# Biases carried in row 127 of relative weights, a hidden tile without an fp32 copy, and gate work moved into the first expert slot

**Profile.** The page is one execution under the profiler, slowest core; times in us unless marked ns, Lnnn a source line. Parts: engine busy times, 40 slices in busy tenths (PEclk is TensorE's granted clock), DMA queues, the critical chain, the costliest instruction groups (busy, mean ns, idle before and its releaser), DMA issues.

```text
span 565.3 us, 13673 instructions
## 1 busy us (share of the span) xinstructions
PE 513.6 (91%) x5115; PEld 400.5 (71%) x5115; DVE 419.6 (74%) x1191; ACT 424.2 (75%) x787; POOL 205.9 (36%) x496
## 2 busy tenths in 40 slices
PE   6967978997999899998999799989999899989996
PEld 5857965785688567875788578866787578756775
DVE  5766577788786968777776878686877786778675
ACT  1575549877786689677976798668967797679894
POOL 6028320287048800882068503880088100000000
PEclk8798797999999999999999999999999999999999
DMA  7810000100020001000020002000100000000000
GB/s 220 240 47 1 11 0 1 43 2 1 10 63 1 2 12 43 20 3 10 6 57 1 10 3 63 1 3 10 43 20 2 11 1 20 2 1 2 20 1 20
DMA packets 25201, 14.53 MB, mean 26 GB/s; under 512 B 9608, under 2 KB 23216, under 8 KB 25136
## 3 DMA queue, kind: packets, MB, share of 16 engines
q1 hardware_dynamic: 24784, 13.52, 9.2%
q10 hardware_dynamic: 352, 0.15, 0.1%
HBM read 10.65 MB, written 3.02 MB: 24 GB/s over the span
## 4 chain that ended last, share of the span: by engine, by line
PE 72%; DVE 15%; ACT 7%; issue 4%; DMA 1%; DVEq 0%; ACTq 0%
PE bank L1433 23%; PE bank L1420 22%; DVE hp L1077 6%; PE bank L1300 3%; ACT hp L618 3%; ACT w1f L614 2%; PE bank L1320 2%; PE bank L1338 2%; PE bank L1410 2%; PE bank L1241 1%; PE bank L1214 1%; PE bank L1341 1%; PE bank L1259 1%; PE bank L1322 1%; PE bank L1330 1%
## 5 line engine op out<-in xcount | busy, mean ns | idle before, releaser
L1077 DVE TENSOR_TENSOR hp<-w1f,hp 128x512 f16<-128x512 f32 x256 | 179.0, 699 | 90.1 <-ACT hp L618 89.4
L1420 PEld LDWEIGHTS bank<-w2p,hp 128*128 128x128 f16 x3072 | 192.4, 98 | 71.3 <-issue 10.7
L614 ACT ACTIVATE w1f<-bank,b1s 128x512 f32<-128x512 f32 x256 | 177.6, 694 | 66.1 <-PE bank L1433 59.9
L1420 PE MATMUL bank<-w2p,hp 128*128 128x128 f16 x3072 | 213.5, 219 | 8.1 <-DVE x_all L1058 8.1
L1433 PE MATMUL bank<-xp,w1p 128*128 128x512 f16 x768 | 209.6, 382 | 5.2 <-ACT hp L618 5.1
L618 ACT ACTIVATE hp<-bank,b1s 128x512 f16<-128x512 f32 x256 | 177.0, 691 | 0.0
L1433 PEld LDWEIGHTS bank<-xp,w1p 128*128 128x128 f16 x768 | 67.8, 98 | 43.4 <-ACT hp L618 6.5
L437 POOL TENSOR_TENSOR Yb<-Yb,Yt 128x120 f32<-128x120 f32 (+14 forms) x210 | 85.0, 405 | 16.5
L1058 DVE SCALAR_TENSOR_TENSOR x_all<-bank,gates,x_all 128x128 f32<-128x128 f32 x256 | 87.5, 344 | 3.5 <-PE bank L1420 1.8
L435 POOL TENSOR_TENSOR Yt<-Zb,Yb 128x120 f32<-128x120 f32 (+14 forms) x210 | 83.1, 396 | 16.5
L409 POOL TENSOR_TENSOR x_all<-Qs,x_all 128x512 f32<-128x512 f32 x6 | 7.7, 1282 | 158.2 <-ACT Qs L516 158.2
(11 more groups left out here) (210 smaller groups left out, 574.5 us busy)
## 6 DMA issues: line engine op xcount, KB each, us to landing
Zb<-lt_blocks SPq DMA_DIRECT2D x7, 512.0 KB, 4.4
x_all<-in_L_attn_out_dram SPq DMA_DIRECT2D x4, 512.0 KB, 5.6
w1f<-in_L_ffn_W_dram SPq DMA_DIRECT2D x1, 2048.0 KB, 10.7
w2f<-in_L_ffn_W_dram SPq DMA_DIRECT2D x8, 256.0 KB, 6.9
out_dram<-x_all SPq DMA_DIRECT2D x8, 256.0 KB, 2.3
lt_blocks<-LT SPq DMA_DIRECT2D x28, 16.0 KB, 1.5
x_blocks<-Yb SPq DMA_DIRECT2D x7, 64.0 KB, 1.5
XTD<-x_blocks SPq DMA_DIRECT2D x28, 16.0 KB, 1.7
```

Source lines behind the costliest of these rows:

```text
L614: act.activation(hf[u % 2], bank[UP[u % 2]][:, :], ACT.Relu, bias=b1s[:, e, c:c + 1], scale=H_SCALE).then_inc(m["hf"], 1)
L1077: dve.tensor_tensor(hp[e % 2][:, 1, c, :], hf[u % 2], hp[e % 2][:, 0, c, :], ALU.subtract).then_inc(m["hlo"], 1)
L1420: ins = pe.matmul(tl(DOWN[e % 2])[:, i, :], hp[e % 2][:, a, c, i * P:(i + 1) * P], w2p[:, w, e, c, :], start=(c == 0 and j == 0), stop=(c ...
```

**Timings so far.**

| | us |
|---|---|
| time, median of 3 runs | 566.28 (564.53 to 566.79) |
| time of the profiled execution | 566.99 |
| its span in the profile | 565.3 |
| TensorE busy | 513.6 (91%) |
| VectorE busy | 419.6 (74%) |
| ScalarE busy | 424.2 (75%) |
| GpSimd busy | 205.9 (36%) |

**Task.**

```python
x = x + attn(layernorm(x))          # per sequence: keys, decays, inverse of I - M, scan over chunks
z = layernorm(x)
probs = softmax(z @ Wr + br)        # 8 experts
gate = probs * keep                 # smallest set of experts that reaches 0.8
h = relu(einsum('bth,ehf->betf', z, W1) + b1[None, :, None, :])   # 128 -> 512
y = einsum('betf,efh->beth', h, W2) + b2[None, :, None, :]
x = x + einsum('bte,beth->bth', gate, y)
```

**Modification.** It has four parts.

1. Biases. Row 127 of W1 and Wr is subtracted from the other rows (W1 on GpSimd, from a copy that a DMA spreads over all partitions; Wr on VectorE), row 127 is replaced by the bias, and row 127 of the normalized tokens is a constant. The activation of a hidden tile then needs no bias and no scale. The fp32 copy is gone: VectorE makes the low part straight from the PSUM bank, and TensorE waits for VectorE before it writes the bank again.
2. The scaling of the normalized tokens goes from VectorE to ScalarE.
3. Key reading, turning and gate products of chunks 2 and 3 (the last 256 tokens of each sequence) go from the gaps of the inversion into slot 0, and their gates are a third part made inside slot 0.
4. The squares of the weights are placed otherwise among the levels of the inversion; both use one scratch area.

```diff
-        for (wrf[:, :], Wr), (br_bc[:, :], row(br).to_broadcast([P, E])) ...
+        (wrf[0:LAST, :], Wr[0:LAST, :]), (wrf[LAST:P, :], row(br)), (wr_last[:, :], Wr[LAST:P, :].to_broadcast([P, E]))
...
+            for lo, hi in ((0, 1), (1, 2), (2, 5), (5, E)):
+                sp.dma_start(w1_last[:, LAST_AT[lo]:LAST_AT[lo] + hi - lo, :],
+                             W1[lo:hi, LAST:P, :].rearrange("e a f -> a e f").to_broadcast([P, hi - lo, F])).then_inc(last_landed, 16)
...
+            def base_weights(e):
+                pool.tensor_tensor(w1f[0:LAST, e, :], w1f[0:LAST, e, :], w1_last[0:LAST, LAST_AT[e], :],
+                                   ALU.subtract).then_inc(w1_based, 1)
+            pool.wait_ge(last_landed, 16 * 4)
+            pool.wait_ge(w_squares, 1)
+            for e in range(2):
+                base_weights(e)
             solve(0, 1)
-            pool.wait_ge(rkT_sb, N * H)
+            pool.wait_ge(w_squares, PIECES)
+            for e in range(2, E):
+                base_weights(e)
+            pool.wait_ge(rkT_sb, 2 * H)
...
             # ScalarE, router preparation
+                if u == 4:
+                    act.wait_ge(m["cols"], done(n, h))
+                    for i in range(TILES):
+                        last = act.activation(xn[h][:, i, :], xg(n, h)[:, i, :], ACT.Identity, scale=mr_["r"][:, i:i + 1],
+                                              bias=mr_["nm"][:, i:i + 1])
+                    last.then_inc(m["xn"], 1)
...
             # ScalarE, slot
-                    act.wait_ge(m["hlo"], done(n, h, UNITS, u))
-                    act.activation(hf[u % 2], bank[UP[u % 2]][:, :], ACT.Relu, bias=b1s[:, e, c:c + 1],
-                                   scale=H_SCALE).then_inc(m["hf"], 1)
...
-                    act.activation(hp[e % 2][:, 0, c, :], bank[UP[u % 2]][:, :], ACT.Relu,
-                                   bias=b1s[:, e, c:c + 1], scale=H_SCALE).then_inc(m["hhi"], 1)
+                    act.activation(hp[e % 2][:, 0, c, :], bank[UP[u % 2]][:, :], ACT.Relu).then_inc(m["hhi"], 1)
+                    if before is None:
+                        if u == 0:
+                            decays_exp(1)
+                        if u in READ_AT:
+                            read_keys(*READ_AT[u])
+                        if u in KEEP_AT:
+                            keep_rkT(*KEEP_AT[u])
+                        if u == GATES_EXP:
+                            gates_exp(2)
+                        if u == DECAYS:
+                            decays_exp(2)
...
             # VectorE, router preparation
-                    for i in range(TILES):
-                        last = dve.tensor_scalar(xn[h][:, i, :], xg(n, h)[:, i, :], mmv[:, i, 0:1], mr_["r"][:, i:i + 1],
-                                                 ALU.subtract, ALU.mult)
-                    last.then_inc(m["xn"], 1)
+                    dve.scalar_tensor_tensor(r["nm"], mmv[:, :, 0], -1.0, r["r"], ALU.mult, ALU.mult).then_inc(m["cols"], 1)
...
             # VectorE, slot
-                    dve.wait_ge(m["hf"], done(n, h, UNITS, u))
-                    dve.wait_ge(m["hhi"], 2 + done(n, h, UNITS, u))
-                    dve.tensor_tensor(hp[e % 2][:, 1, c, :], hf[u % 2], hp[e % 2][:, 0, c, :],
-                                      ALU.subtract).then_inc(m["hlo"], 1)
+                    dve.wait_ge(m["hhi"], done(n, h, UNITS, u))
+                    dve.scalar_tensor_tensor(hp[e % 2][:, 1, c, :], bank[UP[u % 2]][:, :], 0.0, hp[e % 2][:, 0, c, :],
+                                             ALU.max, ALU.subtract).then_inc(m["hlo"], 1)
...
             # VectorE, gaps of the inversion
-                if (k, part) == (3, 0):
-                    read_keys(2, 0)
-                if (k, part) == (3, 1):
-                    read_keys(2, 1)
-                if (k, part) == (4, 0):
-                    read_keys(3, 0)
-                if (k, part) == (4, 1):
-                    weight_bounds()
+                if (k, part) == (2, 1):
                     lengths(1)
                 if (k, part) == (5, 0):
-                    read_keys(3, 1)
+                    weight_bounds()
+                if (k, part) == (5, 1):
                     weight_tops()
-                if (k, part) == (5, 1):
+                if (k, part) == (6, 0):
                     weight_scales()
-                if (k, part) == (6, 0):
                     weight_small()
...
             # TensorE, slot
-                    pe.wait_ge(m["hhi"], done(n, h, UNITS, u))
+                    pe.wait_ge(m["hlo"], done(n, h, UNITS, u))
...
+                    if before is None:
+                        if u in TURN_AT:
+                            if u == 2:
+                                pe.wait_ge(m["lg"], 1)
+                            turn_rk(*TURN_AT[u])
+                        if u in ALPHA_AT:
+                            if u == 8:
+                                pe.wait_ge(rkT_sb, N * H)
+                            for group in ALPHA_AT[u]:
+                                alpha_beta(*group)
+                        if u == 12:
+                            pe.wait_ge(exp_in, 6)
+                        if u == SUMS:
+                            pe.wait_ge(m["acc0"], 1)
+                            decay_sums(2)
+                        if u == 27:
+                            pe.wait_ge(exp_out, 15)
...
             # TensorE, gaps of the inversion
-                if (k, part) == (4, 0):
-                    turn_rk(2, 0)
+                if (k, part) == (4, 1):
                     alpha_beta(1, 0)
-                if (k, part) == (4, 1):
-                    turn_rk(2, 1)
+                if (k, part) == (5, 1):
+                    weight_tops()
                     alpha_beta(1, 1)
-                if (k, part) == (5, 0):
-                    alpha_beta(2, 0)
-                    weight_tops()
-                if (k, part) == (5, 1):
-                    turn_rk(3, 0)
+                if (k, part) == (6, 0):
                     weight_spread()
-                if (k, part) == (6, 0):
-                    turn_rk(3, 1)
-                    alpha_beta(2, 1)
-                if (k, part) == (6, 1):
-                    alpha_beta(3, 0)
...
             # ScalarE, prologue
-            pieces(2, 3)
+            pieces(2)
             for h in range(H):
                 read_keys(1, h)
-            pieces(4)
             att_xt(0, 0, ATT_FIRST[0], 2)
-            pieces(5)
-            keep_rkT(1, 0)
-            keep_rkT(1, 1)
+            pieces(3)
+            last_row()
+            for h in range(H):
+                keep_rkT(1, h)
             att_xt(0, 0, ATT_FIRST[0], 3)
+            pieces(4, 5)
+            att_xt(0, 0, ATT_FIRST[0], 4)
             pieces(6, 7)
-            keep_rkT(2, 0)
-            keep_rkT(2, 1)
-            att_xt(0, 0, ATT_FIRST[0], 4)
+            att_xt(0, 0, ATT_FIRST[0], 5)
```

More of the change, by code:

```diff
@@ L33 @@
 TOP_P = 0.8
-X_SCALE = 16.0
-H_SCALE = 2.0 ** -6
+X_SCALE = 2.0
+LAST = P - 1
 FAR = 1e30
@@ L134, in preln_layer @@
         w2words = w2f[:, :, :, :].rearrange("p e c d -> p (e c d)")
-        squares = (w2p[:, :, :, :, :].rearrange("p a e c d -> p (a e c d)").bitcast(F32),
-                   w1p[:, :, :, :].rearrange("p a e f -> p (a e f)").bitcast(F32))
-        hf = [w1f[:, i, :] for i in range(2)]
+        squares = w2p[:, :, :, :, :].rearrange("p a e c d -> p (a e c d)").bitcast(F32)
+        w1_last = w1p[:, :, :, :].rearrange("p a e f -> p (a e f)").bitcast(F32).rearrange("p (s f) -> p s f", f=F)
+        LAST_AT = (0, 4, 1, 2, 3, 5, 6, 7)
         hp = [sb(f"hp{i}", [P, 2, FB, TILES * P], F16) for i in range(2)]
@@ L151, in preln_layer @@
         mmv = sb("mmv", [P, TILES, 2])
-        mr_ = {k: sb("m_" + k, [P, TILES]) for k in ("ve", "r", "q", "mx", "sum", "rs")}
+        mr_ = {k: sb("m_" + k, [P, TILES]) for k in ("ve", "r", "q", "nm", "mx", "sum", "rs")}
         lg = sb("lg", [P, TILES, E])
@@ L182, in preln_layer @@
         sums = lambda b, k, lo, hi: bank[ZC[b]][:, 2 * G + k * (hi - lo):2 * G + (k + 1) * (hi - lo)]
-        PART = ((0, B), (B, G))
+        PART = ((0, B), (B, 2 * B), (2 * B, G))
+        NORMS = ((0, B), (B, G))
         x_landed = [sem(f"x_landed{n}") for n in range(N)]
@@ L192, in preln_layer @@
         wT_ps, wT_sb = sem("wT_ps"), sem("wT_sb")
-        b1T_ps, b1T_sb = sem("b1T_ps"), sem("b1T_sb")
+        last_landed, b1_landed, w1_based, wr_based = (sem(k) for k in ("last_landed", "b1_landed", "w1_based", "wr_based"))
+        one_set = sem("one_set")
         stats_done, norms_ready = sem("stats_done"), sem("norms_ready")
@@ L207, in preln_layer @@
         m = {k: sem("moe_" + k) for k in
-             ("link", "xn", "xnT_ps", "xhi", "xlo", "lg_ps", "lg", "e", "gate", "gT_ps", "gT", "b2_ps", "acc0",
-              "up_ps", "hf", "hhi", "hlo", "dn_ps", "acc", "stored")}
```

(74 more changed lines are left out.)

67 lines of the change are left out of this document (23 added, 44 removed).

**Predicted.** The prediction took TensorE to limit the slots and the first group's inversion to set the time before them. From 566.3 us it took 6 for the inversion and 7 for seven slots, added 2 for slot 0: 555 us, range 544 to 567.

**Effect.** New time over old: 1.0336, so slower.

The changed kernel takes 584.72 us (median, 581.71 to 585.67) beside 565.4 us of the kernel before (median of four executions; the 566.28 us above are the median of the first three): 1.0336 times as long, with a 95% interval of 1.03 to 1.0372. It is slower by 19 us, where 555 us had been forecast.

What follows compares the result with a forecast made beforehand.

Steps and rivals of the forecast that it cites:

- 2 us of loss: Slot 0: loses the fp32 copies but gains keys, turns, gates and two splits; 2 us slower in sum.
- The prologue's gain: Inversion of the first group: moved work leaves the gaps between products, taking 6 of 10.4 us off.
- 10.4 us: Inversion, five levels after the first: 6.0 us each against 3.96, the difference put down to foreign work in the gaps.
- The 1 us per slot: Seven slots: hidden tiles reach VectorE some 0.7 us sooner without the fp32 copy; 1 us per slot, 7 us.
- help that VectorE loses the token scaling to ScalarE: Slots: TensorE's 13.7 us wait for normalized tokens over seven slots shortens a little; no separate size given.
- The way to the slower side: Eight slots: later bank release and crowded slot 0 give 577 us; slower by over 0.5% had chance 0.1.
- the crowded slot 0: Slot 0, in the slower case: the work gathered there costs another 5 us.
- That second cause: Eight slots, slower case: banks come free only after VectorE's subtraction, stopping TensorE two units later; 1.5 us each.

**Why the prediction was wrong.**

The prediction was 555 us (544 to 567); the change takes 584.72. Main cause: the change put key and gate work of the prologue into slot 0 (the expert work of the first group), where it did not fall into TensorE's idle time, and put eight subtractions on GpSimd that held VectorE up in the prologue. With the moved work put back the kernel took 576.16 us, with the subtractions left out 576.25 us, with both undone 565.24 us, 1.0001 times the kernel before (0.9977 to 1.0025).

- **Slot 0 was mis-sized.** The prediction named the moved work and put 2 us of loss on it without working it out; slot 0 lost 11.7 us (61.8 to 73.5, from TensorE's turns, its transposes, of one group's tokens to those of the next). In the prologue the moved turns of keys and gate products had stood largely in gaps of the inversion, the levels that invert the first group's matrix, while TensorE waited for others. In slot 0 TensorE's busy time grew by 8.2 us, of which the moved turns, gate products and sums are 7.9, and three of the four turns wait besides for ScalarE, which copies the turn before out of its bank behind key reads (4.5 us in all), with the next hidden tiles behind them. With the moved work put back, slot 0 took 59.85 us. What the same work cost in either place shows with the subtractions left out: 11.1 us in slot 0 (71.8 us with it, 60.7 without) and 3.6 us in the prologue (first turns at 76.4 us with it, 72.9 without), by one trace each.
- **The prologue's gain turned into a loss.** The prediction called 10.4 us of the inversion's levels two to six foreign work and took 6 us off for what leaves; the prologue got 4.5 us longer. That emptier gaps shorten a level is right (the fourth level fell from 6.5 to 4.3 us). But the 10.4 us were not all work: in the kernel before, these levels took 30.2 us at a granted clock of 0.83, and with the moved work back in the gaps and the subtractions left out they took 30.3 us at 0.83 in one trace and 26.3 us at 1.00 in another, so some 4 us of them were the clock. And the prediction put nothing on what else the change adds there. GpSimd's eight subtractions take 1.27 us each, and during them VectorE instructions on a few columns took 1.19 us instead of 0.16 to 0.21: three of them in the way of the first tokens, 1.0 us each. With the subtractions left out the kernel took 8.5 us less, and the first tokens' turns began at 72.9 us, 8.0 us earlier than in the changed kernel. That is also 3.5 us earlier than in the kernel before, but whether it is the expected gain isn't shown: it is one execution, the fastest of its run, and two executions with the same inversion differed by 3.7 us there. The Trainium skill, SBUF — State Buffer, section "SBUF: two separate sides", says that VectorE and GpSimd share a pair of ports that one of them holds for a whole instruction, and that VectorE needs it for two SBUF inputs or in a two-port mode. The trace agrees: instructions with two SBUF inputs waited 1.0 to 1.2 us, while a reciprocal among them kept its 0.18 us; some tensor_scalar waited as long, and in which mode they ran no trace here shows.
- **The clock was not in the sum.** With less work in the gaps and TensorE waiting for VectorE, the granted clock fell to 0.50 from 59 to 74 us (0.79 in the kernel before), and a product took 2.07 instead of 1.16 us. Idle matmuls in the gaps brought the product behind the inversion forward by 5.2 us, but the turns by only 2.1, for VectorE then met the subtractions: the total, 583.5 us, can't be told from the changed kernel's. Clock and subtraction aren't two separate sums here: the granted clock from 31 to 66 us was 0.70 to 0.75 in the three traces with the subtractions and without idle matmuls, and 0.85 to 1.00 in the three without the subtractions.
- **The 1 us per slot was there and was spent.** The prediction took 7 us from seven slots for an earlier hidden tile and called it help that VectorE loses the token scaling to ScalarE. The second is the step that failed: ScalarE needs 1.65 us for four tiles where VectorE needs 1.12, and TensorE waits for them in line, 2.17 us per slot instead of 1.86 before. The six slots behind slot 0 took 363.2 us, 362.5 before. With both causes of loss undone and the scaling on VectorE again, these six took 356.2 us (1.0 us less per slot), the wait was 1.44 us, and the kernel took 556.45 us, 0.9848 times the kernel before (0.9821 to 0.9875). That kernel leaves out the subtraction that the bias in row 127 needs, so it shows where the gain went, not a finished kernel. That the gain comes from the earlier hidden tile fits TensorE's waits in these six slots (21.1 us before, 14.1 in the changed kernel, 10.5 here) but wasn't tested by itself; TensorE's busy time there grew (341.4, 347.9 and 344.6 us), and no run shows why beyond the clock (1.00, 0.99 and 1.00).
- **The way to the slower side was half right.** It took 5 us for the crowded slot 0, where 11.7 us were lost, and 1.5 us in each of eight slots for the bank that only VectorE frees, 577 us in all. That second cause is wrong: with the release by VectorE in place and the moved work put back, slot 0 took 59.85 us, less than the 61.81 before, and in the changed kernel the six later slots took 0.7 us more in all. VectorE's subtraction from PSUM costs 687 ns (699 before), as predicted.

The runs leave open whether the subtraction, done at another time or on another engine, would cost less than it did. It wasn't tried; only leaving it out was. They also leave open how much of the 8.5 us that it cost was held-up VectorE and how much the clock behind it: each run has one trace, and the clock differs between executions.

**What to carry to other kernels.**

Work that one engine does in its waiting time costs little there and more wherever that engine is the limit: before moving it, look in which stretch the engine waits and whether the moved work would find its inputs ready there, not only how busy the others are. Work given to an idle GpSimd is not free for VectorE: look at which chains of small VectorE instructions run in the same microseconds. When a step is handed to an engine that has time, ask whether somebody waits for its result in line; then its length counts, not the other engine's load. And before a slow stretch is put down to the work in it, read the granted clock there.

**What was not expected of the hardware.**

A VectorE instruction on one to four columns, 0.16 us by itself, takes 1.0 to 1.2 us behind a 127x512 GpSimd subtraction (1.27 us), again and again: six in a row took 7.2 us in the run with idle matmuls. It goes the other way too. In the kernel before, VectorE's subtraction for the low part reads two tiles from SBUF, and a GpSimd instruction of `solve` that starts just behind it takes 0.96 us; in the changed kernel, where one of the two inputs comes from PSUM, the same instruction at the same place takes 0.45 us. First the kernel before, then the changed one:

```profile
228.92 0.68 DVE L1077 TENSOR_TENSOR hp<-w1f,hp 128x512 f16<-128x512 f32 x1
228.96 0.96 POOL L437 TENSOR_TENSOR Yb<-unit,Yt 128x128 f32<-128x128 f32 x1
```

```profile
244.17 0.68 DVE L1104 SCALAR_TENSOR_TENSOR hp<-bank,hp 128x512 f16<-128x512 f32 x1
244.21 0.45 POOL L447 TENSOR_TENSOR Yb<-unit,Yt 128x128 f32<-128x128 f32 x1
```

All such work on this tile behind the prologue fell from 154 to 115 us. So the change took load off GpSimd in the slots, while its own subtractions held VectorE up in the prologue. And ScalarE's write of a hidden tile took 598 ns without a bias column and a scale, 691 ns with both, for the same 128x512 from PSUM to fp16.
